# A graph network with two expert layers on one core: phases joined by a counting semaphore, and the last stage's sum moved to the matrix engine

### What does this kernel compute?

```
edge_index = stack([src, dst])
x = x + L0_gnn(layernorm(x), src, dst, edge_weight)   # weighted segment sum over edges, then one linear layer
x = x + L0_ffn(layernorm(x))                          # 8 experts, hidden 1024, the best 2 of each token
x = x + L1_gnn(layernorm(x), edge_index)              # two SAGE layers: mean over edges, Wl and Wr
z = layernorm(x)
y = z + moe(z)                                        # 16 experts, hidden 512, the best 2 of each token
x = x + (y - mean(y)) / sqrt(var(y) + 1e-5) * gamma + beta
```

### What does the change do?

The whole program stands in two blocks, closed after the first combine and at the end. Every other phase ends with a join: each engine drains, adds one to one semaphore and waits until five more have been counted. Semaphores are cleared only where a block closes.

The first combine runs its five turns unrolled; in each turn it makes the root and reciprocal for its five tiles, and while the next turn runs it normalises the tiles of the turn before. The table is stored in five DMAs of five tiles. The edge records of the second and third segment sum are loaded in this combine, once, and those phases no longer load them or wait for them.

The last combine is a phase of its own: ACT writes the normalised row tile and two diagonal matrices of the expert weights, PE sums three products in one bank, DVE takes statistics from the bank and scales from it, one group of five behind, and GpSimd adds beta to the residual.

```diff
-            nc.clear_and_free_semaphores(open_sems)
-            nc.all_engine_barrier()
-            open_sems.clear()
+            if then_clear:
+                blocks.close()
+                nc.clear_and_free_semaphores(open_sems)
+                nc.all_engine_barrier()
+                ...
+                return
+            block, s_join = now[0], now[1]
+            now[2] += 5
+            n = now[2]
+            def join(eng):
+                eng.drain()
+                eng.sem_inc(s_join, 1)
+                eng.wait_ge(s_join, n)
...
-                block = ctx.enter_context(nc.Block())
+                block = now[0]
...
-                    pool.wait_ge(*pool_ready)
+                    if which == 0:
+                        pool.wait_ge(s_ready, 1)
...
+                                if m == 0 and t > 0:
+                                    post_dve(dve, ch, post, t - 1, b)
...
+        def post0_dve(dve, ch, p, g, b):
+            if b == 0:
+                dve.wait_ge(p["root"], g + 1)
+                ch.link(dve.reciprocal(stats[:, g * RG:(g + 1) * RG, 1], stats[:, g * RG:(g + 1) * RG, 1]))
+            n = g * RG + b
+            dve.tensor_scalar(rows(acc, n), rows(resid, n), stats[:, n:n + 1, 0], stats[:, n:n + 1, 1],
+                              ALU.subtract, ALU.mult).then_inc(p["ln"], 1)
...
-            sp.wait_ge(p["ln"], NB)
-            sp.dma_start(table_view(tab[1]), acc[:, 0:NB * D].rearrange("p (t d) -> p t d", d=D)).then_inc(p["tab"], 16)
-            sp.wait_ge(p["tab"], 16)
+            sp.dma_start(wbuf[:, GAP + 3:GAP + 3 * (EC + 1)].rearrange("p (t f) -> p t f", f=3),
+                         rec_dram[1].rearrange("(p t) c -> p t c", p=P)).then_inc(p["recs"], 16)
+            for g in range(NB // RG):
+                a, e = g * RG, (g + 1) * RG
+                sp.wait_ge(p["ln"], e)
+                sp.dma_start(table_view(tab[1])[:, a:e, :], acc[:, a * D:e * D].rearrange("p (t d) -> p t d", d=D))\
+                    .then_inc(p["tab"], 16)
...
-        moe_combine(1, post1_dve, post1_act, post1_sp, post1_sems, True)
+        with phase(then_clear=True) as ctx:
+            ...
+                def operands(n):
+                    b = n % RING2
+                    at_least(act, s_y, n - RING2 + 1)
+                    for s in range(2):
+                        act.activation(diag[:, b, s, :], ident[:, :], ACT.Copy, scale=prob[:, s, n:n + 1])
+                    act.activation(x_in[:, b, :], rows(resid, n), ACT.Identity, bias=nmr[:, n:n + 1],
+                                   scale=stats[:, n:n + 1, 1]).then_inc(s_row, 1)
+            ...
+                    at_least(pe, s_scaled, n - SLOTS + 1)
+                    pe.matmul(to, ident[:, :], x_in[:, n % RING2, :], start=True, stop=False)
+                    pe.matmul(to, diag[:, n % RING2, 0, :], Y[:, g % 2, 2 * b, :], start=False, stop=False)
+                    pe.matmul(to, diag[:, n % RING2, 1, :], Y[:, g % 2, 2 * b + 1, :], start=False, stop=True)\
+                        .then_inc(s_y, 1)
+            ...
+                for g in range(NB // RG):
+                    for n in range(g * RG, (g + 1) * RG):
+                        measure(n)
+                        if g > 0:
+                            if n % RG == 0:
+                                scale(n - RG)
+                            elif n % RG == 1:
+                                inverse(g - 1)
+                                scale(n - RG)
+                                finish(n - RG - 1)
+                            else:
+                                scale(n - RG)
+                                finish(n - RG - 1)
+                    ...
+                for n in range(NB - RG, NB):
+                    scale(n)
+                inverse(NB // RG - 1)
+                for n in range(NB - RG, NB):
+                    finish(n)
```

More of the change, by code:

```diff
@@ L95, in new_sem, with phase, _ @@
             return open_sems[-1]
+        blocks = top.enter_context(ExitStack())
+        now = [blocks.enter_context(nc.Block()), new_sem("join0"), 0, 0]
         @contextmanager
-        def phase():
+        def phase(then_clear=False):
             with ExitStack() as ctx:
                 yield ctx
-            nc.clear_and_free_semaphores(open_sems)
-            nc.all_engine_barrier()
-            open_sems.clear()
+            if then_clear:
+                blocks.close()
+                nc.clear_and_free_semaphores(open_sems)
+                nc.all_engine_barrier()
+                open_sems.clear()
+                now[3] += 1
+                now[:] = [blocks.enter_context(nc.Block()), new_sem(f"join{now[3]}"), 0, now[3]]
+                return
[6 more added lines that the diff above has]
+                eng.wait_ge(s_join, n)
+            @block.sync
+            def _(sp):
+                join(sp)
+            @block.gpsimd
+            def _(pool):
+                join(pool)
+            @block.vector
+            def _(dve):
+                join(dve)
+            @block.scalar
+            def _(act):
+                join(act)
+            @block.tensor
+            def _(pe):
+                join(pe)
         tab = [nc.dram_tensor(f"table{i}", (NB * P, D), f32).ap() for i in range(3)]
@@ L598, in segment_sum @@
                 s_w, s_merge, s_ready = sem("w"), sem("merge"), sem("ready")
-                pool_ready, act_ready = ((s_ready, 1), (s_ready, 2)) if which == 0 else ((s_rec, 16), (s_rec, 16))
                 m = edge_map[which]
@@ L646, in relay @@
                                 sp.sem_inc(s_done, 1)
-                    sp.dma_start(recs[:, 1:, :], rec_dram[which].rearrange("(p t) c -> p t c", p=P))\
-                        .then_inc(s_rec, 16)
+                    if which == 0:
+                        sp.dma_start(recs[:, 1:, :], rec_dram[0].rearrange("(p t) c -> p t c", p=P))\
+                            .then_inc(s_rec, 16)
                     extra_sp(sp, s_w, relay)
@@ L670, in _ @@
                         dve.memset(acc, 0.0).then_inc(s_zero, 1)
-                    dve.wait_ge(s_rec, 16)
                     if which == 0:
+                        dve.wait_ge(s_rec, 16)
                         ch = Chain(dve, s_merge)
@@ L724, in _ @@
                 def _(act):
-                    act.wait_ge(*act_ready)
+                    if which == 0:
+                        act.wait_ge(s_ready, 2)
                     def turn(t):
@@ L1198, in moe_combine @@
             target = resid if m == 0 else acc
-            with phase() as ctx:
+            with phase(then_clear=(m == 0)) as ctx:
                 sem = lambda n: new_sem(f"cb{m}_{n}")
@@ L1263, in turn @@
                         dve.tensor_copy(stats[:, ds(t * RG, RG), :], agg[:, :, :]).then_inc(s_cp, 1)
+                        if m == 0:
+                            dve.wait_ge(s_cp, t + 1)
+                            v = stats[:, t * RG:(t + 1) * RG, 1]
+                            dve.tensor_scalar(v, v, EPS, None, ALU.add).then_inc(post["var"], 1)
                     if m == 1:
                         dve.wait_ge(post["w"], 32)
-                    if to_tokens:
+                    if m == 0:
                         for t in range(NB // RG):
[L1269 to L1272, removed]
                             turn(t)
+                        for b in range(RG):
+                            post_dve(dve, ch, post, NB // RG - 1, b)
+                        return
+                    for t in range(NB // RG):
+                        turn(t, t % 2)
                     dve.wait_ge(s_cp, NB // RG)
@@ L1365, in post0_sems @@
         def post0_sems(ctx):
-            p = {k: new_sem(f"post0_{k}") for k in ("var", "root", "ln", "tab")}
+            p = {k: new_sem(f"post0_{k}") for k in ("var", "root", "ln", "tab", "recs")}
             return p
-        def post0_dve(dve, ch, p):
-            ln_rows_dve(dve, p["ln"])
+        def post0_dve(dve, ch, p, g, b):
[5 more added lines that the diff above has]
+                              ALU.subtract, ALU.mult).then_inc(p["ln"], 1)
         def post0_act(act, p):
-            ln_root_act(act, p["var"], p["root"], 1)
+            for g in range(NB // RG):
+                act.wait_ge(p["var"], g + 1)
+                v = stats[:, g * RG:(g + 1) * RG, 1]
+                act.activation(v, v, ACT.Sqrt).then_inc(p["root"], 1)
         def post0_sp(sp, p, fetch_rows):
-            sp.wait_ge(p["ln"], NB)
-            sp.dma_start(table_view(tab[1]), acc[:, 0:NB * D].rearrange("p (t d) -> p t d", d=D)).then_inc(p["tab"], 16)
-            sp.wait_ge(p["tab"], 16)
+            sp.dma_start(wbuf[:, GAP + 3:GAP + 3 * (EC + 1)].rearrange("p (t f) -> p t f", f=3),
[5 more added lines that the diff above has]
+                    .then_inc(p["tab"], 16)
+            sp.wait_ge(p["tab"], 16 * NB // RG)
+            sp.wait_ge(p["recs"], 16)
         moe_combine(0, post0_dve, post0_act, post0_sp, post0_sems, False)
```

(112 more changed lines are left out.)

### What did one profiled run look like?

One profiled execution on the slowest core, in us unless ns is written; L12 is line 12 of the kernel. 1 busy time (PEld: TensorE's weight loads), 2 busy tenths in 40 slices (PEclk: granted clock), 3 DMA queues, 4 the chain that ended last, 5 costly groups with the idle time before them and its releaser, 6 DMA issues. The chain is left out here.

```text
span 3306.4 us, 63373 instructions
## 1 busy us (share of the span) xinstructions
PE 2349.6 (71%) x8174; PEld 1496.4 (45%) x8175; DVE 1683.3 (51%) x4754; ACT 849.8 (26%) x3093; POOL 2065.8 (62%) x2135
## 2 busy tenths in 40 slices
PE   2989666666674999993067777787776777479970
PEld 1444333333364677662034444455443444356650
DVE  8778555555553222221555555543555555633338
ACT  1444333333330222221022222222222222112220
POOL 3777677777766777776477777722777777024430
PEclk9999877777775999997578788888888887579995
DMA  1100134434412111111333333312333333431122
GB/s 57 42 2 2 44 127 130 130 130 130 130 31 89 34 33 31 34 33 35 120 114 117 105 117 118 105 47 69 103 105 105 105 105 105 157 109 62 63 74 94
DMA packets 133735, 276.12 MB, mean 84 GB/s; under 512 B 48273, under 2 KB 78587, under 8 KB 130182
## 3 DMA queue, kind: packets, MB, share of 16 engines
q0 software_dynamic: 91616, 195.37, 20.1%
q1 hardware_dynamic: 35158, 72.83, 6.1%
q10 hardware_dynamic: 6864, 6.90, 0.6%
HBM read 237.86 MB, written 37.09 MB: 83 GB/s over the span
## 5 line engine op out<-in xcount | busy, mean ns | idle before, releaser
L661 POOL DMA_INDIRECT seg_table_G<-table,wbuf x1248 | 1184.6, 949 | 555.7 <-issue 357.7
L752 PE MATMUL bank<-seg_table_G,seg_table_hot 128*128 x2640 | 998.9, 513 | 629.5 <-DVE seg_table_hot L695 300.9
L752 PEld LDWEIGHTS bank<-seg_table_G,seg_table_hot 128*128 128x128 f32 x2640 | 545.4, 237 | 1065.9 <-issue 1009.0
L738 ACT ACTIVATE seg_table_wl<-wbuf,minus 128x1 f32 x1320 | 375.7, 294 | 820.7 <-SPq L646 521.5
L702 DVE TENSOR_TENSOR wbuf<-wbuf,bank 128x256 f32 (+1 forms) x1320 | 555.6, 421 | 23.0 <-issue 4.7
L695 DVE TENSOR_SCALAR seg_table_hot<-iota_row,seg_table_wl 128x128 f32<-128x128 f32 x880 | 266.3, 303 | 456.1 <-ACT seg_table_wl L738 447.6
L198 POOL DMA_INDIRECT records<-rec,pos_dst x416 | 405.3, 974 | 126.8 <-issue 126.8
L1124 ACT ACTIVATE ff_hT<-bank,ff_b 128x128 f32<-128x128 f32 x704 | 194.5, 377 | 643.6 <-PE bank L1083 643.6
L1091 PE MATMUL bank<-wbuf,ff_hT 128*128 x1408 | 326.5, 381 | 8.3 <-ACT ff_hT L1124 3.5
L1073 PE MATMUL bank<-wbuf,ff_xT 128*128 x704 | 327.9, 601 | 2.5 <-DVE ff_xT L1137 1.5
L357 PE MATMUL bank<-wbuf 128*128 128x416 f32 x768 | 281.0, 527 | 52.0 <-ACT wbuf L323 52.0
(11 more groups left out here) (240 smaller groups left out, 1961.8 us busy)
## 6 DMA issues: line engine op xcount, KB each, us to landing
seg_table_G<-table,wbuf POOLq DMA_INDIRECT x1248
wbuf<-in_m_w SPq DMA_DIRECT2D x8, 2048.0 KB
wbuf<-in_m_w SPq DMA_DIRECT2D x16, 1024.0 KB, 5.4
slots_y<-ff_y SPq DMA_DIRECT2D x56, 128.0 KB
records<-rec,pos_dst POOLq DMA_INDIRECT x416
table<-wbuf SPq DMA_DIRECT2D x2, 3200.0 KB
tokens_x<-wbuf ACTq DMA_DIRECT2D x10, 640.0 KB
cb_Y<-tokens_y SPq DMA_DIRECT2D x5, 1280.0 KB, 6.0
```

Of the source, the lines that this page charges most:

```text
L661: pool.indirect_dma_start(G[:, a:a + D], None, table[:, :], bass.IndirectOffsetOnAxis(recs[:, t + 1, 0:1].bitcast(i32), 0))\
L738: act.activation(wl[:, b, 1:2], r[:, 2:3], ACT.Identity, bias=minus[:, ds(blk[j], 1)]).then_inc(s_wl, 1)
L752: pe.matmul(banks[b % RES][:, 0:WIDE], hot[:, b, :], G[:, ds(at[j], WIDE)], start=True, stop=True)\
```

### How long did it take before?

| what | measured |
|---|---|
| median of three runs | 3308.83 us |
| the profiled execution: its own time, its span | 3308.12 us, 3306.4 us |
| busy share of PE, DVE, ACT, POOL | 71%, 51%, 26%, 62% |
| first combine, 1550 to 1635 us: busy DVE, POOL, PE | 47.77, 47.31, 0.00 us; granted clock 0.50 |
| last combine, 3209 to 3306 us: busy DVE, ACT, PE | 74.19, 1.51, 0.00 us; granted clock 0.51 |
| barrier after the clearing (L103), all engines | 11 times |
| the five fetches of Y (1280 KB each) in the last combine | 6.0 us from issue to landing |
| ACT, 128x128 tile, ff_hT L1124 | four in 1.14 us |
| PE, four matmuls of 512 columns, L1073, near 3100 us | 1.88 us |

### What did the forecast say?

The prediction took the change to act on stretches where PE does nothing and one engine or one DMA sets the time. Savings of 24 + 4 + 32 + 9 = 69 us gave 3240 us, between 3226 and 3256.

### Did it help?

New time over old: 0.984, so faster.

The changed kernel takes 3255.11 us (median of 4 runs, 3251.21 to 3255.75) against 3307.43 us before; the ratio is 0.984 (95% interval 0.982 to 0.986), 52 us less. Its profiled execution spans 3253.7 us.

A forecast was written before the change was run, and what follows sets the result against it.

The forecast's parts named there:

- Last stage, 32 us forecast: Last combine, VectorE alone before: three VectorE passes a tile, 25 tiles at 1.65 us, about 60 us instead of 91.
- Joins, 9 us forecast for nine: Nine phase ends lose the clearing and the second meeting, estimated at 1 us each, 9 us.
- First combine, 24 us forecast: Serial 31.7 us after the first combine's gathers: only five tiles' normalisation, a fifth's store and block closing stay; 24 go.
- 4.1 for the third sum's records: Start of the third segment sum: its load of records goes, saving 4.1 us.
- The segment sums and the experts keep their own limits: Segment sums and experts: their own limits stay as before; no term in the sum of savings.
- The bad case: Last stage: ACT and PE alternate at low clock, 3.5 us a tile; first-combine gathers slowed by stores; 3316 us, slower 0.02.

### Why was the prediction right, and where it was wrong?

The prediction of 3240 us, range 3226 to 3256, held the 3255 us, but only at its edge: it summed savings of 69 us, and 52 came. That 3255.1 fell inside 3256 is in part luck, as no term of the sum or of the range allowed for the largest of the misses below. The kernel is faster because the last stage no longer works on VectorE alone (32 us in the trace), because the first combine normalises and stores while it gathers and loads the edge records early (21 us), and because phases end with a count (8 us). It is about 12 us less fast than that makes it, because the new last stage put a tensor addition on GpSimd, which lengthened GpSimd's instructions for indirect transfers from the first phase on.

On one chip the steps add up. The kernel before took 3305.8 us. With the new last stage alone it was 3283.4 (22.4 less); with the new first combine and the early load of the edge records too, 3262.4 (21.0 less); with the counted joins, which is the whole change, 3254.3 (8.2 less).

- **Last stage, 32 us forecast: the size right, the limit not.** It was summed from three VectorE passes a tile at some 1.6 us with PE close behind, 7 us until Y arrives and 11 at the end, "about 60 us instead of 91". The trace shows 59.6 instead of 91.9, and 1.54 us a tile on the mean. But VectorE did not set that: between 3204 and 3242 us it was busy for 28 of 38 us and waited for PE's bank, while PE was busy for 34. Of the chain that ended last, from 3190 us to the end, PE's products were 54% and VectorE's two passes of scaling 7%. PE and ScalarE, which share a ring of two operand buffers, wait for each other (0.38 and 0.35 us in the steady stretch). PE left the 1.2 GHz level after the first tiles (granted clock 0.50, then 1.00), and so its pace came out near the one forecast for VectorE, which was luck.
- **Joins, 9 us forecast for nine: right.** With the clearing and the second meeting put back at every phase end the kernel was 8.2 us slower (3262.4 against 3254.3); one boundary measured 1.08 us against 0.24. The price of 1 us each was an estimate for which the prediction names no row. Before that run I took a join to be worth next to nothing, from a look at the 0.8 us between the last drain and the next instruction; nine times 0.8 us was the answer.
- **First combine, 24 us forecast, and 4.1 for the third sum's records: mis-sized.** Together they measured 21.0 us. The first gather from the new table did come some 24 us earlier (in the changed kernel with the old phase ends, 77.6 us after the combine's start instead of 101.9), but the first matmul only 22.5, because VectorE spends 5.65 us clearing the sums and makes no one-hot matrix for PE in that time. In the third sum the gathers start 3.4 us sooner, counted from VectorE's clearing, and the first matmul only 0.4. The gathers that start early soon wait for PE, so the sum does not end sooner by as much: the second sum's took 526.6 us instead of the 524.1 they took with the records loaded in the phase and the first combine as before. The forecast took the load of the records to be the last wait at a sum's start; it was one of two nearly equal waits. With the load put back in both phases the kernel was about 6 us slower, of which the traces place 2.6. What the combine's own gathers lost beside the five stores is small: a mean of 974 ns against 953 where nothing is stored, 1 us for all 50.
- **"The segment sums and the experts keep their own limits": the step that failed.** The segment sums kept the limit, GpSimd's stream of indirect transfers one after another, but the limit itself moved. A gather's median went from 946 to 953 ns, and the period from one to the next from 1.251 to 1.258 us. With the last stage alone changed, that stage began 11.8 us later, and the three segment sums and the writing of the sorted records were 11.2 us longer. With the 25 additions of beta taken off GpSimd (beta left out), gathers were 949 ns and the ratio to the kernel before was 0.9806 instead of 0.9839 to 0.9845, 11 to 13 us. With one addition put into the last phase of the kernel before, gathers were 957 ns and the kernel 11.8 us slower (3323.3 against 3311.4). This is the missing term, and it is most of the 17 us between 69 and 52.

The bad case that the prediction named, 3316 us, did not come. ScalarE and PE do take turns over their ring, but a tile takes 1.54 us and not 3.5, and the combine's gathers lost 1 us. Nor does its sum come out: 3.5 instead of 1.65 us for 25 tiles is 46 us, which would be 3286 us, and nothing in the prediction gives the other 30.

How one tensor instruction late in the program lengthens instructions milliseconds ahead of it is not shown. It is not the joins or the block's length, since the last stage alone in an otherwise unchanged kernel does it, and not the new stage's semaphores or layout, since they stayed when only the additions were taken out. It isn't every GpSimd instruction either: the MEMSETs (one of 1127 ns) and most IOTAs stay within 2 ns, and only the shortest pair of IOTAs of the routing phases went from a median of 173 to 176 ns. The Trainium skill, GPSIMD Engine Reference, section "Instruction dispatch", says that each core of GpSimd runs a resident dispatcher that finds the entry for an instruction's opcode and calls it, at tens of cycles for each instruction. An entry found later when the program holds one more kind of instruction would be one guess at the 7 ns, though it leaves open why the MEMSETs kept their time; no run here looks into the dispatcher.

### What carries over to other kernels?

Where an engine works through a thousand equal instructions on the path, read the median of one in both traces before anything else: 7 ns each were 12 us here. Before a kind of instruction that GpSimd doesn't yet run is put on it in a program that lives on its indirect transfers, price it over the whole program and not in its own stage. Only a tensor addition was tried here; its 25 instructions would have had to save 12 us in the last stage only to pay for being there. On VectorE the same addition took 0.41 us in the kernel before, so 25 are 10 us by that estimate, on an engine that had about 10 of 38 us free in the new stage; that was not run. And when a wait is taken away at a phase's start, look for the wait that ends beside it: in the third sum the gathers came 3.4 us sooner and the matmuls 0.4. Where three engines of a stage are nearly equally busy, the waits name the limit: the stage planned for VectorE's pace ran at PE's and ScalarE's.

### What did the runs show of the hardware that was not expected?

One TENSOR_TENSOR on GpSimd, of 612 ns and at the end of a program, lengthened its indirect DMA instructions from the first phase on: their median was 946 and 949 ns in the two profiles without one, 953 to 957 ns in the six with one. In the sort, the first phase, the median time from one indirect transfer to the next was 1.266 and 1.268 us without and 1.274 to 1.277 with. The changed kernel itself shows 953 ns in one profile and 957 in another, so a difference of 7 or 8 ns between two profiles (946 and 953, 949 and 957) is worth no more than the times beside it: 11.8 us for the one addition, between the medians of five and nine runs on one chip, whose ranges do not touch (3322.5 to 3325.2 and 3308.1 to 3314.1 us).

The short last stage depends on a steady supply. In the profile with the clearing and the second meeting put back at every phase end, PE stood for 3.55 us at the fourth group of tiles and came back at the lower clock (two products of 256 columns in 1.19 and 1.06 us instead of 0.59). Timeline of that kernel:

```profile
3236.26 1.19 PE L1801 MATMUL bank<-end_x,ident 128*128 128x256 f32 x2 [3.55 <-issue]
...
3237.25 1.06 PE L1802 MATMUL bank<-end_Y,end_diag 128*128 128x256 f32 x2
```

The granted clock was 0.66 over 3235 to 3245 us and 1.00 in the next 10, and its last stage took 62.9 us where the others took 58.2 to 62.1.
